# One PSUM bank instead of two for the running output sums of a recurrent layer

## The chip, the cores and the metric

The kernel runs on one core of one Trainium2 chip. The metric is the device time of one execution in microseconds, the median of several runs.

## The reference, cut to what matters

The model is a small image transformer: patch embedding of 32 images with 64 tokens each, width 256, then four pairs of a mixing layer and a feed-forward layer, each followed by a layer norm. The change lies in the second mixing layer (the delta rule), a recurrence over the 64 tokens of each image, for 16 heads of size 16:

```
q = silu(x @ Wq); k = silu(x @ Wk), normed; v = x @ Wv      # heads of 16
beta = 2 * sigmoid(x @ Wbet); a = sigmoid(x @ Wf)
def step(S, inp):                     # one token; S is 16 x 16 for each image and head
    Sd = a * S
    u  = vt - k . Sd
    Sn = Sd + beta * outer(k, u)
    o  = q . Sn
    return Sn, o
o = scan over 64 tokens
o = o * rsqrt(mean(o * o, over a head) + 1e-6) * norm_w
return o @ Wo
```

## The kernel before, in words

The program is written by hand: each engine has its own list of instructions, carried out in order, and the engines wait for each other by counting semaphores. `delta_layer` holds five such lists, one for each engine. A step of the recurrence is one `t` of `for t in range(TOK)` with `TOK = 64`. 512 chains (32 images by 16 heads) lie on 128 partitions in 4 groups; they are worked on as two halves, `h = 0` and `h = 1`, of two groups each. The state `S` stands in PSUM twice (banks 0 and 1, banks 2 and 3) and changes place at each step.

In step `t`, for each half in turn:

- VectorE multiplies the state by the key (L1640, `prod`, waits for `state{h}`), sums it up with the value (L1643, `u`), and makes the outer product (L1645, `outer`).
- ScalarE fades the state into its other place (L1542, two instructions for each half, waits for `prod_made{h}`), places the next value (L1508), which raises `faded{h}`, and copies the state to SBUF (`copy_out`, L1513). After both halves it copies the output of three steps ago from PSUM to SBUF (`store_out(t - 3)`, L1517), which raises `o_made`.
- TensorE adds the outer product to the faded state (`add_outer`, L1422, waits for `faded{h}` and `outer_made{h}`, raises `state{h}`), and then does one half of `sum_folded(t - 2)` (L1431): four of the eight matmuls by an identity that sum the folded products of state and query into `o_sum`. The order on TensorE in a step is thus `add_outer(t, 0)`, first half of `sum_folded(t - 2)`, `add_outer(t, 1)`, second half of `sum_folded(t - 2)`. The profile counts two matmuls for each fp32 matmul of the program.
- GpSimd multiplies the copied state by the query (L1697) and folds the product once (L1700, raises `qs_folded`).

In steps 22, 40 and 58 ScalarE squares a chunk of finished outputs (`square_out`, L1523), and in steps 24 to 26, 42 to 44 and 60 to 62 TensorE sums these squares over a head (`sum_squares`, L1440) at the end of the step. When its 64 steps are over, VectorE turns the sums of squares into means (`mean_square`, L1623), takes the last product (L1652, waits for both halves of the last state), and norms the outputs.

The lines of TensorE that the change touches are these:

```
if h == 0:
    pe.wait_ge(sem("qs_folded"), t + 1)
    if t > 1:
        pe.wait_ge(sem("o_made"), t - 1)
```

`o_made` at `t - 1` says that the copy of `sum_folded(t - 2)` is over, so that its bank may be written again.

Of the kernel before, what the change touches and what calls it, by code (L numbers as in the profile page):

```python
# [31 lines left out]
HD = D // HEADS  # L32
# [16 lines left out]
CG = 4  # L49
# [55 lines left out]
def transposes(pe, out, src, ident, chunks):  # L105

    for c in range(chunks):
        ins = pe.transpose(out[:, c, :], src[:, c * P:(c + 1) * P], ident)  # L108
    return ins
# [1009 lines left out]
def vit_rest(nc, io, banks, H, ident, ident_bf, minus_half, const, const_in, scores_all, top, which, gate, xn_rows,  # L1119
# [4 lines left out]
    with ExitStack() as ctx:  # L1124
# [42 lines left out]
        with ExitStack() as work:  # L1167
# [3 lines left out]
            with ExitStack() as buffers:  # L1171
                experts = expert_layer(nc, buffers, work_sem, io, banks, ident, const, const_in, scores_all, top, which, gate,
                                       xn_rows, token_rows, lambda sp: [load(sp) for load in loads])
            delta = delta_layer(nc, work_sem, io, banks, H, ident, minus_half, token_rows, gate, chains, rates, front,
                                delta_chain_buffers(nc, work), experts["all_sent"],
                                [sem(f"stored_o{g}") for g in range(CG)], first_loads,
# [52 lines left out]
CUTS = (0, 18, 36, 54)  # L1229
CHUNKS_O = len(CUTS) - 1  # L1230
# [31 lines left out]
def delta_layer(nc, sem, io, banks, H, ident, minus_half, token_rows, gate, chains, rates, front, chain, all_sent,  # L1262
# [15 lines left out]
    q, k, v, o = (chain[n] for n in "qkvo")  # L1278
# [4 lines left out]
    def by_state(ap):  # L1283
        return ap.rearrange("p (g v k) -> p g v k", g=CG, v=HD)
# [8 lines left out]
    products = [by_state(front["ys"][:, 2 * i:2 * i + 2, :, :].rearrange("p n k d -> p (n k d)")) for i in range(2)]  # L1293

    def state(b):
        return banks[:, b:b + 2, :].rearrange("p b (g v k) -> p (b g) v k", v=HD, k=HD)

    S = [state(0), state(2)]
    o_sum = [banks[:, b, 0:CG * HD].rearrange("p (g v) -> p g v", g=CG) for b in (5, 7)]
    u = banks[:, 4, 0:CG * HD].rearrange("p (g v) -> p g v", g=CG)  # L1300
    halves = [slice(2 * h, 2 * h + 2) for h in range(2)]
    outs = [chains[n].rearrange("g (b h) (d t) -> g h d b t", h=HEADS, d=HD) for n in "qkv"]

    def o_n2(n):
        return banks[:, 6, CG * CUTS[n]:CG * CUTS[n + 1]].rearrange("p (g t) -> p g t", g=CG)

    def chunk_squares(n):
        return squares[:, :, 0:CG * (CUTS[n + 1] - CUTS[n])]

    def turned_bank(t):  # L1310
        return banks[:, t % 2, 0:D].rearrange("p (c n) -> p c n", c=DC)

    def rate_bank():
        return banks[0:2 * HEADS, 1, :]

    def ticks(steps, last):
        for tick in range(last):
            for lag, per, count, step in steps:
                if tick >= lag and (tick - lag) % per == 0 and (tick - lag) // per < count:
                    step((tick - lag) // per)  # L1320
# [51 lines left out]
    def tensor(pe):  # L1372
        def turn(t):
            if t >= 2:
                pe.wait_ge(sem("xT_copied"), t - 1)
            if t % NT == 1 and t > NT:
                pe.wait_ge(sem("rate_made"), t // NT)
            pe.wait_ge(sem("ln_done"), t + 1)
            transposes(pe, turned_bank(t), H[:, t, :], ident[:, :], DC).then_inc(sem("xT_made"), 1)

        def project(first):
            def step(g):
                pe.wait_ge(sem("xT_copied"), NT * g + NT)
                for m in (first, first + 1):
                    if g:
                        pe.wait_ge(sem(f"made{m}"), g)
                    for c in range(DC):
                        ins = pe.matmul(banks[:, 2 + m, :], w[:, c, m * P:(m + 1) * P], xT[g % 2][:, c, :],
                                        start=(c == 0), stop=(c == 1))
                    ins.then_inc(sem(f"sums{m}"), 1)  # L1390
            return step

        def project_half(half, pieces):
            at = slice(half * NT // 2 * P, (half + 1) * NT // 2 * P)
            pe.wait_ge(sem("xT_copied"), (half + 1) * NT // 2)
            for m in pieces:
                for c in range(DC):
                    ins = pe.matmul(banks[:, 2 + m, at], w[:, c, m * P:(m + 1) * P], xT[0][:, c, at],
                                    start=(c == 0), stop=(c == 1), skip_group_check=True)
                if half:  # L1400
                    ins.then_inc(sem(f"sums{m}"), 1)

        def first_half(_):
            project_half(0, (2, 3, 4, 5, 0, 1))

        def second_half(first):
            def step(g):
                if g:
                    project(first)(g)
                else:  # L1410
                    project_half(1, (first, first + 1))
            return step

        def rate_sums(g):
            for c in range(DC):
                ins = pe.matmul(rate_bank(), w_rate[:, c, :], xT[g % 2][:, c, :], start=(c == 0), stop=(c == 1))
            ins.then_inc(sem("rate_sums"), 1)

        def add_outer(t, h):
            pe.wait_ge(sem(f"faded{h}"), t + 1)  # L1420
            pe.wait_ge(sem(f"outer_made{h}"), t + 1)
            pe.matmul(S[(t + 1) % 2][:, halves[h], :, :], ident[:, :], outer[:, halves[h], :, :], start=False,  # L1422
                      stop=True, skip_group_check=True).then_inc(sem(f"state{h}"), 1)

        def sum_folded(t, h):
            if h == 0:
                pe.wait_ge(sem("qs_folded"), t + 1)
                if t > 1:
                    pe.wait_ge(sem("o_made"), t - 1)
            for n in range(FOLDED // 2 * h, FOLDED // 2 * (h + 1)):  # L1430
                ins = pe.matmul(o_sum[t % 2], ident[:, :], products[t % 2][:, :, :, n], start=(n == 0),  # L1431
                                stop=(n == FOLDED - 1))
            if h:
                ins.then_inc(sem("o_folded"), 1)

        def sum_squares(n, part):
            if part == 0:
                pe.wait_ge(sem("o_squared"), n + 1)
            for d in range(*SUM_PARTS[part]):
                ins = pe.matmul(o_n2(n), ident[:, :], chunk_squares(n)[:, d, :]  # L1440
                                .rearrange("p (g t) -> p g t", g=CG), start=(d == 0), stop=(d == HD - 1))
            if part == len(SUM_PARTS) - 1:
                ins.then_inc(sem("o_summed"), 1)

        pe.wait_ge(sem("weights"), 32)
        ticks([(1, 1, T, turn), (3, 1, 1, first_half), (5, 4, CG, second_half(2)), (5, 4, CG, rate_sums),
               (6, 4, CG, second_half(4)), (7, 4, CG, second_half(0))], T + 4)
        pe.wait_ge(sem("zeroed"), 1)
        pe.wait_ge(sem("rate_made"), CG)
        pe.wait_ge(sem("made0"), CG)  # L1450
        pe.wait_ge(sem("made1"), CG)
        for b in (1, 0):
            for h in range(2):
                ins = pe.matmul(banks[:, 2 * b + h, :], ident[:, :], zeros, start=True, stop=True)
                if b == 0:
                    ins.then_inc(sem(f"state{h}"), 1)
        for t in range(TOK):
            for h in range(2):
                add_outer(t, h)
                if t >= 2:  # L1460
                    sum_folded(t - 2, h)
            for n in range(CHUNKS_O):
                if 0 <= t - CUTS[n + 1] - 6 < len(SUM_PARTS):
                    sum_squares(n, t - CUTS[n + 1] - 6)
        for h in range(2):
            sum_folded(TOK - 2, h)

    def scalar(act):
# [38 lines left out]
        def place_values(t, h):  # L1507
            return act.copy(prod[:, halves[h], :, HD], v[:, halves[h], :, t])  # L1508
# [5 lines left out]

        def store_out(t):
            act.wait_ge(sem("o_folded"), t + 1)
            act.copy(o[:, :, :, t], o_sum[t % 2]).then_inc(sem("o_made"), 1)  # L1517

        def square_out(n):
            act.wait_ge(sem("o_made"), CUTS[n + 1])  # L1520
# [15 lines left out]
        for t in range(TOK):  # L1536
            for h in range(2):
# [3 lines left out]
                for g in (2 * h, 2 * h + 1):  # L1541
                    ins = act.activation(S[(t + 1) % 2][:, g, :, :].rearrange("p v k -> p (v k)"),  # L1542
                                         S[t % 2][:, g, :, :].rearrange("p v k -> p (v k)"), ACT.Copy,
                                         scale=rate[:, g, 1, t:t + 1])
                if t + 1 < TOK:
                    act.wait_ge(sem(f"u_made{h}"), t + 1)
                    ins = place_values(t + 1, h)
# [5 lines left out]
            for n in range(CHUNKS_O):  # L1553
                if t == CUTS[n + 1] + 4:
                    square_out(n)
        store_out(TOK - 3)
        store_out(TOK - 2)
        act.wait_ge(sem("o_made"), TOK - 1)
# [8 lines left out]
    def vector(dve):  # L1567
# [51 lines left out]
                                        bcast(f[:, 0, g % 2, :], 1, HD), ALU.mult))  # L1619

        def mean_square(n):
            dve.wait_ge(sem("o_summed"), CHUNKS_O)
            once.mark(dve.tensor_scalar(n2[:, :, CUTS[n]:CUTS[n + 1]], o_n2(n), 1.0 / HD, 1e-6, ALU.mult, ALU.add))  # L1623

        for t in range(T):
# [1101 lines left out]
```

## Time and profile before

| | |
|---|---|
| median of 3 runs | 1378.83 us (1377.03 to 1380.33) |
| the profiled execution | 1378.83 us, its span 1377.2 us |
| busy share of the span | TensorE 84%, VectorE 58%, ScalarE 43%, GpSimd 38% |
| the recurrence | from 659.9 us to 934 us of the span |
| a step of it | 4.17 us |

The busy shares are averages over stages with different limits. The change touches the recurrence alone, so the rows further down are those of that stretch. In a row of the order of time, the first number is the start in microseconds from the start of the span, the second the time that the piece took, then come engine, line and operation; brackets at the end give the idle time of the engine ahead of it and what ended it. Pieces of one kind that follow each other are drawn together as one row (x8). An instruction can start before the one ahead of it on its engine is over, since each has a part that overlaps.

### The profile page before, as it was taken

To read this page: it belongs to the slowest core of one execution; us is meant where nothing else is said; L and a number is where in the kernel's file an instruction comes from. 1 tells how busy PE (TensorE), PEld (TensorE's weight loads), DVE (VectorE), ACT (ScalarE), POOL (GpSimd) and SP (SyncE) were. 2 spreads that over 40 slices of the span, in tenths; PEclk is the share of its full clock that TensorE was granted. 3 is DMA by queue.
4 is the path that set the end of the run, shared out by engine and by line. 5 is a ranking of instruction groups with operands and counts; after the bars stand their busy time and mean duration, and the time that the engine had idled before them with its cause. 6 is when DMAs were issued, how large, how long until landed. Compare 5 with 4: busy or idle time off the path is not lost. (4 is left out here: it accounts for less than half of the span.)

```text
span 1377.2 us, 24939 instructions
## 1 busy us (share of the span) xinstructions
PE 1162.9 (84%) x9227; PEld 893.3 (65%) x9227; DVE 803.7 (58%) x1850; ACT 587.3 (43%) x1468; POOL 521.5 (38%) x565
## 2 busy tenths in 40 slices
PE   6999985699999999688689999994899999777854
PEld 4666663598999999543355656563677777655533
DVE  3666665321212121465899999994576776422886
ACT  2445542211121212155677777771244444334554
POOL 0111111232333323343688888882121222020657
PEclk9999996799999999899899999996899999878975
DMA  4111100799888887388000000002000040037601
GB/s 138 44 47 37 43 13 12 290 333 374 318 331 315 331 313 291 105 205 217 5 1 1 1 1 1 1 1 80 10 12 9 13 188 1 1 117 249 184 19 58
DMA packets 83353, 162.26 MB, mean 118 GB/s; under 512 B 44128, under 2 KB 62176, under 8 KB 77216
## 3 DMA queue, kind: packets, MB, share of 16 engines
q1 hardware_dynamic: 55536, 111.23, 23.6%
q0 software_dynamic: 10512, 45.10, 8.6%
q10 hardware_dynamic: 17184, 4.33, 1.5%
q8 instruction: 75, 1.23, 0.4%
q14 instruction: 46, 0.38, 0.1%
HBM read 134.28 MB, written 26.35 MB: 117 GB/s over the span
## 5 line engine op out<-in xcount | busy, mean ns | idle before, releaser
L922 PE MATMUL banks<-rowsT,w_up 128*128 128x128 f32 x1716 | 199.4, 276 | 0.0
L922 PEld LDWEIGHTS banks<-rowsT,w_up 128*128 128x128 f32 x1716 | 196.3, 193 | 0.1
L1431 PEld LDWEIGHTS banks<-ys,ident 128*128 128x128 f32 x1008 | 127.7, 191 | 99.8 <-POOL ys L1700 65.8
L1697 POOL TENSOR_TENSOR ys<-xT_d,q_by_time 128x1024 f32<-128x1024 f32 x63 | 149.2, 2368 | 42.6 <-ACT xT_d L1513 42.6
L1431 PE MATMUL banks<-ys,ident 128*128 128x64 f32 x1008 | 136.3, 291 | 21.8 <-POOL ys L1700 21.7
L1422 PE MATMUL banks<-made,ident 128*128 128x512 f32 x256 | 136.9, 617 | 14.5 <-DVE made L1645 14.4
L1542 ACT ACTIVATE banks<-banks,rate 128x256 f32<-128x256 f32 x256 | 104.0, 444 | 69.1 <-DVE made L1640 68.7
L936 PE MATMUL banks<-w_down,hT 128*128 128x256 f32 x468 | 107.5, 379 | 0.6 <-DVE res L1101 0.6
L1091 DVE TENSOR_TENSOR hT<-banks,silu 64x128 f32<-64x128 f32 x39 | 11.0, 283 | 165.6 <-ACT silu L979 165.6
L1643 DVE TENSOR_REDUCE banks<-made 128x32 f32<-128x544 f32 x128 | 93.2, 728 | 4.4
L864 POOL DMA_DIRECT2D w_down<-in_down_w x39 | 22.8, 585 | 186.5 <-PE banks L936 178.4
L936 PEld LDWEIGHTS banks<-w_down,hT 128*128 128x128 f32 x468 | 85.9, 190 | 11.0 <-issue 1.0
L1842 POOL TENSOR_TENSOR agg_b<-agg_b,minus_half 128x1 f32<-128x1 f32 x48 | 28.5, 593 | 170.0 <-DVE agg_b L2060 168.9
L1640 DVE TENSOR_TENSOR made<-banks,ka 128x512 f32<-128x512 f32 x128 | 87.6, 684 | 6.5 <-PE banks L1422 3.9
L1645 DVE TENSOR_TENSOR made<-kb,banks 128x512 f32<-128x512 f32 x128 | 88.0, 687 | 4.4
L1700 POOL TENSOR_TENSOR ys<-ys 128x512 f32<-128x512 f32 x63 | 79.3, 1258 | 4.9
L969 ACT COPY rowsT<-banks 128x256 f32<-128x256 f32 x39 | 14.5, 373 | 146.6 <-PE banks L108 146.6
L1513 ACT COPY xT_d<-banks 128x512 f32<-128x512 f32 x126 | 73.2, 581 | 0.0
L1101 DVE COPY res<-banks 128x256 f32<-128x256 f32 x39 | 16.6, 425 | 75.2 <-PE banks L936 75.2
L462 PE MATMUL banks<-w_tok,patches 128*128 128x256 f32 x192 | 51.2, 405 | 7.1 <-DMA patches<-in_patches 7.1
L2460 POOL TENSOR_TENSOR agg<-agg,minus_half 128x1 f32<-128x1 f32 x48 | 31.5, 657 | 60.6 <-DVE agg L2513 60.5
L454 POOL TENSOR_TENSOR ss<-ss,minus_half 128x1 f32<-128x1 f32 x16 | 8.8, 549 | 117.0 <-DVE ss L712 117.0
(313 smaller groups left out, 2350.5 us busy)
## 6 DMA issues: line engine op xcount, KB each, us to landing
w_up<-in_up_w SPq DMA_DIRECT2D x39, 1408.0 KB
w_down<-in_down_w POOLq DMA_DIRECT2D x39, 768.0 KB, 5.6
inter<-res_x SPq DMA_DIRECT2D x16, 512.0 KB, 3.1
back<-inter SPq DMA_DIRECT2D x15, 512.0 KB, 4.2
patches<-in_patches SPq DMA_DIRECT2D x16, 384.0 KB, 3.3
f<-in_f SPq DMA_DIRECT2D x6, 1024.0 KB, 10.7
ys<-token_rows SPq DMA_DIRECT2D x16, 256.0 KB, 2.8
xn_rows<-xn_all SPq DMA_DIRECT2D x16, 128.0 KB, 1.7
```

The costliest lines, as they stand in the source:

```text
L462: ins = pe.matmul(X, patches[t % SLOTS_IN][:, c, :], w_tok[:, c, :], start=(c == 0), stop=(c == PC - 1), skip_group_check=True)
L922: ins = pe.matmul(out[:, m * P:(m + 1) * P], w[:, c, m * P:(m + 1) * P], x[:, c, :], start=(c == 0), stop=(c == 1))
L936: ins = pe.matmul(Y, hT[j % 2][:, c, :], w_down[j % DEEP][:, c, :], start=(c == 0), stop=(c == FULL))
L1422: pe.matmul(S[(t + 1) % 2][:, halves[h], :, :], ident[:, :], outer[:, halves[h], :, :], start=False, stop=True, skip_group_check=True).the ...
L1431: ins = pe.matmul(o_sum[t % 2], ident[:, :], products[t % 2][:, :, :, n], start=(n == 0), stop=(n == FOLDED - 1))
L1513: act.copy(Sc[n % 2][:, halves[h], :, :], S[n % 2][:, halves[h], :, :]).then_inc(sem("state_copied"), 1)
L1542: ins = act.activation(S[(t + 1) % 2][:, g, :, :].rearrange("p v k -> p (v k)"), S[t % 2][:, g, :, :].rearrange("p v k -> p (v k)"), ACT.Copy,
L1640: dve.tensor_tensor(prod[:, at, :, 0:HD], S[t % 2][:, at, :, :], bcast(ka[:, t, at, :], 2, HD), ALU.mult).then_inc(sem(f"prod_made{h}"), 1)
L1643: dve.tensor_reduce(u[:, at, :], prod[:, at, :, :], AX.X, ALU.add).then_inc(sem(f"u_made{h}"), 1)
L1645: dve.tensor_tensor(outer[:, at, :, :], bcast(kb[:, t, at, :], 2, HD), bcast(u[:, at, :], 3, HD), ALU.mult).then_inc(sem(f"outer_made{h}"), 1)
L1697: pool.tensor_tensor(qs[:, :, :, :], Sc[(t + 1) % 2][:, :, :, :], bcast(qt[:, t, :, :], 2, HD), ALU.mult).then_inc(sem("qs_made"), 1)
L1700: pool.tensor_tensor(qs[:, :, :, 0:FOLDED], qs[:, :, :, 0:FOLDED], qs[:, :, :, FOLDED:2 * FOLDED], ALU.add).then_inc(sem("qs_folded"), 1)
```

## The change

The two places of `o_sum` (banks 5 and 7, taken in turn) become one (bank 5). With one place, TensorE may begin `sum_folded(t)` only when the copy of `sum_folded(t - 1)` is over: it waits for `o_made` at `t`, from `t = 1` on. The sums of squares of the third chunk move from bank 6 to the freed bank 7, and VectorE waits at each chunk's mean for that chunk's sum alone, no longer for all three; the first two chunks are still in one bank.

```
-    o_sum = [banks[:, b, 0:CG * HD].rearrange("p (g v) -> p g v", g=CG) for b in (5, 7)]
+    o_sum = banks[:, 5, 0:CG * HD].rearrange("p (g v) -> p g v", g=CG)
...
     def o_n2(n):
-        return banks[:, 6, CG * CUTS[n]:CG * CUTS[n + 1]].rearrange("p (g t) -> p g t", g=CG)
+        return banks[:, 6 + n // 2, CG * CUTS[n]:CG * CUTS[n + 1]].rearrange("p (g t) -> p g t", g=CG)
...
             if h == 0:
                 pe.wait_ge(sem("qs_folded"), t + 1)
-                if t > 1:
-                    pe.wait_ge(sem("o_made"), t - 1)
+                if t:
+                    pe.wait_ge(sem("o_made"), t)
             for n in range(FOLDED // 2 * h, FOLDED // 2 * (h + 1)):
-                ins = pe.matmul(o_sum[t % 2], ident[:, :], products[t % 2][:, :, :, n], start=(n == 0),
+                ins = pe.matmul(o_sum, ident[:, :], products[t % 2][:, :, :, n], start=(n == 0),
                                 stop=(n == FOLDED - 1))
...
             act.wait_ge(sem("o_folded"), t + 1)
-            act.copy(o[:, :, :, t], o_sum[t % 2]).then_inc(sem("o_made"), 1)
+            act.copy(o[:, :, :, t], o_sum).then_inc(sem("o_made"), 1)
...
         def mean_square(n):
-            dve.wait_ge(sem("o_summed"), CHUNKS_O)
+            dve.wait_ge(sem("o_summed"), n + 1)
```

## Rows read from the trace of the kernel before

**Rows 1.** Groups by line of the whole run: busy us, mean ns | idle before, releasers.

```profile
L1640 DVE TENSOR_TENSOR made<-banks,ka 128x512 f32<-128x512 f32 x128 | 87.6, 684 | 6.5 <-PE banks L1422 3.9 <-ACT made L1508 2.5
```

**Rows 2.** Stretches: length, busy us (x instructions) of each engine, granted TensorE clock, DMA.

```profile
core 0: us, PE busy (x) PEld busy (x) DVE busy (x) ACT busy (x) POOL busy (x), PEclk, DMA share, GB/s
662.00:666.00 4.00, 3.70 (x4) 1.01 (x4) 3.72 (x7) 1.94 (x7) 0.00 (x0) 0.53 0.00 0
666.00:670.00 4.00, 2.32 (x5) 0.60 (x4) 3.86 (x7) 2.82 (x8) 1.22 (x1) 1.00 0.00 0
...
680.00:700.00 20.00, 18.00 (x97) 11.88 (x97) 19.34 (x30) 15.53 (x45) 17.34 (x10) 1.00 0.01 1
```

**Rows 3.** Order of time over one step and the start of the next.

```profile
699.81 0.68 DVE L1640 TENSOR_TENSOR made<-banks,ka 128x512 f32<-128x512 f32 x1
...
700.37 1.26 POOL L1700 TENSOR_TENSOR ys<-ys 128x512 f32<-128x512 f32 x1
...
700.53 0.81 ACT L1542 ACTIVATE banks<-banks,rate 128x256 f32<-128x256 f32 x2 [0.59 <-DVE made L1640]
...
701.44 0.58 ACT L1513 COPY xT_d<-banks 128x512 f32<-128x512 f32 x1
...
701.68 1.14 PE L1431 MATMUL banks<-ys,ident 128*128 128x64 f32 x8 [0.41 <-POOL ys L1700]
701.89 0.68 DVE L1640 TENSOR_TENSOR made<-banks,ka 128x512 f32<-128x512 f32 x1
701.91 0.28 ACT L1517 COPY chain_o<-banks 128x64 f32<-128x64 f32 x1
...
702.64 1.06 PE L1422 MATMUL banks<-made,ident 128*128 128x512 f32 x2
...
703.54 1.04 PE L1431 MATMUL banks<-ys,ident 128*128 128x64 f32 x8
...
703.98 0.68 DVE L1640 TENSOR_TENSOR made<-banks,ka 128x512 f32<-128x512 f32 x1
...
704.40 1.05 PE L1422 MATMUL banks<-made,ident 128*128 128x512 f32 x2
```

**Rows 4.** Order of time in steps 24 and 25, where squares are summed.

```profile
766.97 1.48 PE L1440 MATMUL banks<-w_delta,ident 128*128 128x72 f32 x12
...
768.29 1.07 PE L1422 MATMUL banks<-made,ident 128*128 128x512 f32 x2
...
769.40 0.69 DVE L1640 TENSOR_TENSOR made<-banks,ka 128x512 f32<-128x512 f32 x1 [0.69 <-PE banks L1422]
...
774.02 0.69 DVE L1640 TENSOR_TENSOR made<-banks,ka 128x512 f32<-128x512 f32 x1 [0.36 <-PE banks L1422]
```

**Rows 5.** Order of time ahead of the recurrence: ScalarE releases TensorE's weight load.

```profile
599.72 0.60 ACT L1471 ACTIVATE H<-H,shift_d,agg_d 128x256 f32<-128x256 f32 x1 [1.53 <-issue]
...
600.43 0.20 PEld L108 LDWEIGHTS banks<-ident,H 128*128 128x128 f32 x2 [3.18 <-issue]
```

**Rows 6.** Order of time: VectorE's half 1 in step 3, then the recurrence's end.

```profile
674.77 0.68 DVE L1640 TENSOR_TENSOR made<-banks,ka 128x512 f32<-128x512 f32 x1
...
929.66 0.68 DVE L1640 TENSOR_TENSOR made<-banks,ka 128x512 f32<-128x512 f32 x1
...
931.59 0.28 ACT L1517 COPY chain_o<-banks 128x64 f32<-128x64 f32 x1
931.75 0.36 DVE L1623 TENSOR_SCALAR n<-banks 128x72 f32<-128x72 f32 x2
...
931.99 1.04 PE L1431 MATMUL banks<-ys,ident 128*128 128x64 f32 x8
...
934.01 1.23 DVE L1652 TENSOR_TENSOR made<-banks,q_by_time 128x1024 f32<-128x1024 f32 x1 [1.90 <-PE banks L1422]
...
934.82 0.28 ACT L1517 COPY chain_o<-banks 128x64 f32<-128x64 f32 x1 [2.95 <-PE banks L1431]
...
935.53 2.03 PE L1431 MATMUL banks<-ys,ident 128*128 128x64 f32 x16 [0.75 <-POOL ys L1700]
```

## The prediction

> **What bounds the kernel now.** I read four views. The groups by line say who waits. VectorE's state product (L1640) runs 128 times, twice a step, and in the whole recurrence it stands idle for 6.5 us only [rows 1]. The stretches say the same: between 680 and 700 us VectorE is busy for 19.34 of 20.00 us, TensorE for 18.00, GpSimd for 17.34, ScalarE for 15.53 [rows 2]. So the recurrence is bound by VectorE, but three engines follow closely, and any wait in a loop that comes back to VectorE needs little to pass it. The order of time gives that loop [rows 3]: the product of half 1 starts at 699.81, the product of half 0 of the next step at 701.89 (2.08 later), that of half 1 again at 703.98. One step is thus 703.98 - 699.81 = 4.17 us, with no gap on VectorE.
>
> What the reader is to see next is TensorE's place in that step. The first half of `sum_folded` (L1431) starts at 701.68, with a wait that ends on GpSimd's fold (700.37 + 1.26 = 701.63). Behind it in the same list stands `add_outer(t, 1)` (L1422), which starts at 702.64 and ends at 703.70. Its result is what VectorE's product at 703.98 needs. So that product has 703.98 - 703.70 = 0.28 us to spare, a little less after the handing over.
>
> **The change part by part.** *The new wait.* It replaces the wait for the copy of two sums ago by a wait for the copy of the last sum. The first half of `sum_folded(t - 2)` in step t now needs `store_out(t - 3)`, which is the last thing that ScalarE does in the same step t. ScalarE's list up to there hangs on the product of half 1: fade at 700.53 (released by L1640, as the bracket says), value, state copy at 701.44, output copy at 701.91 to 702.19 [rows 3]. That is 702.19 - 699.81 = 2.38 us behind the product of half 1. Before, TensorE's half sum had started 0.51 us ahead of the end of this copy.
>
> So a new loop closes, all of it inside one step: product of half 1, ScalarE up to the end of its output copy, half a sum on TensorE, `add_outer(t, 1)`, next product of half 1. Its length:
> - product start to the copy's end: 2.38 us [rows 3];
> - ScalarE's end to TensorE's start: no row of the recurrence has it. The nearest is ahead of it, where an activation ends at 599.72 + 0.60 = 600.32 and the weight load starts at 600.43: 0.11 us [rows 5]. The lower bound is the handing over from GpSimd, 701.68 - 701.63 = 0.05 us. For an upper bound I take 0.22, 0.11 for each of the two waits that stand ahead of this matmul, should they be handed over one after the other. I take 0.11, since it is the same pair of engines;
> - half a sum, from its start to the start of `add_outer`: 702.64 - 701.68 = 0.96 us [rows 3];
> - `add_outer` to VectorE's product where VectorE does wait for it: 769.40 - 768.29 = 1.11 us [rows 4].
>
> The sum is 2.38 + 0.11 + 0.96 + 1.11 = 4.56 us against 4.17, so 0.39 us more a step; with the ends of the second term it is 0.33 to 0.50.
>
> How many steps? The wait is there from `sum_folded(1)` in step 3 to step 63. It delays the product of half 1 of steps 4 to 63, which is 60 periods: from 674.77 to 929.66 us [rows 6]. 60 x 0.39 = 23.4 us.
>
> *What is late next.* Behind the waiting half sum on TensorE stand `add_outer(t, 1)`, the second half sum and the next `add_outer(t + 1, 0)`. The starts follow each other by 0.96, 0.90 (703.54 - 702.64) and 0.86 us (704.40 - 703.54) [rows 3]. So half 0's product of step t + 2 could start 2.38 + 0.11 + 0.96 + 0.90 + 0.86 + 1.11 = 6.32 us behind half 1's of step t. VectorE's own order gets there at 4.56 + 2.08 = 6.64. This second loop stays hidden by 0.32 us. GpSimd is later by the same 0.39 a step as all others, and its fold now ends about 0.9 us ahead of TensorE's need; that is cover, no cost.
>
> *Nine steps with sums of squares.* Before, they already delayed half 0's product, by 0.69 us in the first step of a burst and by 0.36 in the next ones [rows 4]; all such idle is 3.9 us over eight places [rows 1]. The first adds 1.32 us to TensorE (768.29 - 766.97), the others about 1.1. Carrying the starts above through a burst by hand, half 0's product comes 7.64 instead of 6.64 us behind, 1.0 late, but half 1's new loop is then no longer the latest. After three such steps the burst has cost about 1.0 us over 3 x 4.56, where it cost 1.4 over 3 x 4.17. So two bursts give back 0.4 us each; with the last, cut off by the end, the three give back 1.1. A few tenths that the steps with squares and copies on ScalarE cost before disappear in the same way (60 steps of 4.17 plus 3.9 are 254.1 us, the rows give 254.89), 0.7 us.
>
> *The end.* In step 63 there is no value to place, so the output copy ends at 931.59 + 0.28 = 931.87, and TensorE's half sum started at 931.99 anyway, behind the squares [rows 6]. The new wait costs 0 to 0.2 us there. The last sum starts at 935.53, released by GpSimd, and the copy it would now wait for ends at 934.82 + 0.28 = 935.10: nothing.
>
> *The means of squares.* VectorE's two means ran at 931.75, right at the end of its last step, and it then stood idle for 1.90 us until the last state [rows 6]. Waiting for fewer chunks can't move what follows; should the means start later, that idle covers it. The moved bank changes no instruction. Both at nothing; a gain is excluded beyond the 0.36 us of their own time.
>
> Sum: 23.4 - 1.1 - 0.7 + 0.2 = 21.8, so 22 us. The profiled execution took 1378.83 us (span 1377.2), which is also the median of the runs, so 1378.8 + 22 = 1401 us. All that follows the recurrence shifts as a block.
>
> **The rivals.** *The wait is hidden (not slower).* If ScalarE's copy ended ahead of GpSimd's fold, the time would stay 1379. It decides at the loop's length: it would have to be 0.39 us shorter, so the copy's end 0.39 us earlier than it is. For it: ends of matmuls are modelled. Against it: start to start, the rows leave no doubt of the order, and VectorE waited as soon as squares came between. Here the copy's end stands behind the start of the next sum, so the trace speaks against it. Chance 0.04, with the case that ScalarE runs ahead by a way I don't see.
>
> *Both halves late.* If the hand-overs or the matmuls behind a wait are longer than in the rows, the second loop (two half sums in a row) passes VectorE too. It decides when TensorE's part grows by more than 0.32 us a step. At 0.6 to 0.9 us a step instead of 0.39 the time is 1378.8 + 60 x 0.6 to 0.9 = 1415 to 1433. Chance 0.07.
>
> *The clock falls.* TensorE will idle about 0.8 us a step where it idled 0.4. Were the granted clock at its lower level, 1.2 instead of 2.4 GHz, the four matmul groups of a step (0.96 + 0.90 + 0.86 and about 0.9, 3.6 us) would take up to 7.2, which alone is 3 us more a step, or 180 us: 1560; a tenth of the stretch like that would give 18 us more, 1420. Against it: between 666 and 670 us TensorE was busy for 2.32 of 4.00 us and the granted clock was 1.00, where before, at 662 to 666, it had been 0.53 [rows 2]. The new loop keeps it busier than that. The Trainium skill, same page, section "A second HAM failure mode: psum-queue depth-cycling", reports a kernel whose short idles between groups of matmuls made the clock go up and down; by that rule it would be this rival, and the row at 666 us speaks against it. Chance 0.03.
>
> *Faster.* Only the means or fewer alternations could do it, for 0.36 us at most. Chance under 0.01.
>
> **How the numbers follow.** A measurement of this kernel can tell some 0.2% (2.8 us) from no change. My forecast has 0.86, the wait hidden 0.04, both halves 0.07, the clock 0.03. The ends of the hand-over give 60 x 0.33 - 1.6 = 18 us and 60 x 0.50 - 1.6 = 28 us, so 1397 to 1407. The other terms, all from starts and ends of single pieces, may be off by another 0.07 us a step together, which is 4 us, so I set 1393 to 1412; the rest, about 0.16, lies outside. Slower by over 0.2%: 0.95; within 0.2%: 0.04; faster: 0.01.
>
> **What would show it.** A step of 4.5 to 4.6 us; on VectorE an idle of 0.3 to 0.4 us ahead of half 1's product only, released by L1422; TensorE's first half sum released by ScalarE's L1517, no longer by GpSimd's fold, about 0.1 us behind its end; the granted clock at 1.00; nothing changed ahead of 674 us and behind the recurrence. I am wrong if the half sum still starts on the fold, if half 0's product waits in ordinary steps as well, or if ScalarE's chain of 2.38 us changes its length.

## The result, and the profile after

The changed kernel takes 1398.78 us (median of 4 runs, 1390.93 to 1405.37), the kernel before took 1377.93 us (4 runs, 1376.82 to 1380.33). The medians of these few runs differ by 20.9 us. The ratio is 1.0162, with a 95% interval of 1.0135 to 1.0188, which is 22 us slower (0.0162 x 1377.93 = 22.3). The forecast was 1401 us, 22 us slower.

The groups by line of the kernel after show who waits now:

```profile
L1431 PE MATMUL banks<-ys,ident 128*128 128x64 f32 x1008 | 135.0, 289 | 44.7 <-ACT chain_o L1517 43.5 <-POOL ys L1700 1.1
L1640 DVE TENSOR_TENSOR made<-banks,ka 128x512 f32<-128x512 f32 x128 | 87.9, 687 | 23.6 <-PE banks L1422 20.9 <-POOL kb L1678 2.5
```

VectorE's state product idled for 3.9 us behind `add_outer` (L1422) in [rows 1] and idles for 20.9 us now; and TensorE's folded sum (L1431), which GpSimd's fold released in [rows 3], is released by ScalarE's output copy (L1517), for 43.5 us. The order of time over one step after shows the loop whole:

```profile
717.99 0.69 DVE L1640 TENSOR_TENSOR made<-banks,ka 128x512 f32<-128x512 f32 x1 [0.31 <-PE banks L1422]
718.16 1.27 POOL L1700 TENSOR_TENSOR ys<-ys 128x512 f32<-128x512 f32 x1
...
718.72 0.81 ACT L1542 ACTIVATE banks<-banks,rate 128x256 f32<-128x256 f32 x2 [0.99 <-DVE made L1640]
...
719.63 0.58 ACT L1513 COPY xT_d<-banks 128x512 f32<-128x512 f32 x1
720.09 0.68 DVE L1640 TENSOR_TENSOR made<-banks,ka 128x512 f32<-128x512 f32 x1
720.11 0.28 ACT L1517 COPY chain_o<-banks 128x64 f32<-128x64 f32 x1
...
720.50 0.97 PEld L1431 LDWEIGHTS banks<-ys,ident 128*128 128x128 f32 x8 [1.62 <-issue]
720.52 1.11 PE L1431 MATMUL banks<-ys,ident 128*128 128x64 f32 x8 [0.82 <-ACT chain_o L1517]
...
721.46 1.06 PE L1422 MATMUL banks<-made,ident 128*128 128x512 f32 x2
...
722.35 1.04 PE L1431 MATMUL banks<-ys,ident 128*128 128x64 f32 x8
...
722.55 0.69 DVE L1640 TENSOR_TENSOR made<-banks,ka 128x512 f32<-128x512 f32 x1 [0.30 <-PE banks L1422]
```

From one product of half 1 to the next it is 722.55 - 717.99 = 4.56 us, where [rows 3] had 4.17. The product's idle in the rows is 0.30 us, not 0.39. Before, each product started 0.09 us ahead of the end of the outer product in front of it: 701.89 in [rows 3], against 701.29 + 0.69 = 701.98 in this row of the kernel before.

```profile
701.29 0.69 DVE L1645 TENSOR_TENSOR made<-kb,banks 128x512 f32<-128x512 f32 x1
```

This overlap is gone as well for a product that waits. The product of half 0 (720.09) has no idle at all. The stretches show that the granted clock stayed at full speed (1.00 in each stretch of 20 us from 680 to 960 us), with TensorE at 16.18 of 20 us instead of 18.00 in [rows 2]:

```profile
core 0: us, PE busy (x) PEld busy (x) DVE busy (x) ACT busy (x) POOL busy (x), PEclk, DMA share, GB/s
...
720.00:740.00 20.00, 16.18 (x89) 11.05 (x90) 18.16 (x28) 13.98 (x42) 15.98 (x9) 1.00 0.00 1
```

In a burst of squares (steps 24 and 25), half 0's product is the one that waits, and half 1's is not late, as the order of time after says:

```profile
781.85 0.69 DVE L1640 TENSOR_TENSOR made<-banks,ka 128x512 f32<-128x512 f32 x1 [0.30 <-PE banks L1422]
...
783.83 1.07 PE L1422 MATMUL banks<-made,ident 128*128 128x512 f32 x2
...
784.94 0.69 DVE L1640 TENSOR_TENSOR made<-banks,ka 128x512 f32<-128x512 f32 x1 [0.92 <-PE banks L1422]
...
787.03 0.68 DVE L1640 TENSOR_TENSOR made<-banks,ka 128x512 f32<-128x512 f32 x1
...
796.54 0.68 DVE L1640 TENSOR_TENSOR made<-banks,ka 128x512 f32<-128x512 f32 x1
```

The three steps of this burst take 796.54 - 781.85 = 14.69 us from one product of half 1 to another. The same three steps of the kernel before take 780.74 - 766.55 = 14.19 us:

```profile
766.55 0.68 DVE L1640 TENSOR_TENSOR made<-banks,ka 128x512 f32<-128x512 f32 x1
...
780.74 0.68 DVE L1640 TENSOR_TENSOR made<-banks,ka 128x512 f32<-128x512 f32 x1
```

And at the ends of the recurrence, first half 1's product of step 3 and then the last two steps:

```profile
681.47 0.68 DVE L1640 TENSOR_TENSOR made<-banks,ka 128x512 f32<-128x512 f32 x1
...
954.64 1.07 PE L1422 MATMUL banks<-made,ident 128*128 128x512 f32 x2
...
955.33 0.27 ACT L1517 COPY chain_o<-banks 128x64 f32<-128x64 f32 x1
...
955.74 1.11 PE L1431 MATMUL banks<-ys,ident 128*128 128x64 f32 x8
...
957.84 0.68 DVE L1640 TENSOR_TENSOR made<-banks,ka 128x512 f32<-128x512 f32 x1
...
958.43 1.26 PE L1440 MATMUL banks<-w_delta,ident 128*128 128x72 f32 x10
...
959.76 0.29 ACT L1517 COPY chain_o<-banks 128x64 f32<-128x64 f32 x1
...
960.44 1.04 PE L1431 MATMUL banks<-ys,ident 128*128 128x64 f32 x8
...
962.46 1.22 DVE L1652 TENSOR_TENSOR made<-banks,q_by_time 128x1024 f32<-128x1024 f32 x1 [2.17 <-PE banks L1422]
```

The 60 periods took 957.84 - 681.47 = 276.37 us, against 254.89 in [rows 6]: 21.5 us. From there to the last product it is 4.62 us against 4.35.

**A yardstick free of the rest.** The time of a run moves by some 10 us with what lies ahead of the recurrence and behind it: the first state product starts at 656.50 us in one profile and at 666.64 in another, and in two profiles of the changed kernel the part behind the last product takes 441.7 and 436.7 us. The recurrence itself hardly moves. Measured from the first state product (L1640) to the last (L1652) and to the last mean of squares behind it (L1658; some kernels have these lines a few numbers further down), the profiles give, in us:

| kernel | first to last product | first product to last mean |
|---|---|---|
| before | 274.08 | 278.74 |
| after | 295.82 | 300.20 |
| after, once more | 296.03 | 300.42 |
| only the wait | 295.85 | 300.23 |
| output copy earlier | 274.68 | 279.45 |
| both `add_outer` first | 274.81 | 280.87 |
| after, two copies | 310.38 | 315.19 |
| before, two copies | 274.16 | 279.07 |
| before, squares spread | 271.43 | 274.99 |
| copy earlier, squares spread | 270.87 | 275.87 |
| the same, means wait for all | 272.31 | 275.83 |

The change costs 295.82 - 274.08 = 21.7 us by the first column, which is what was measured on the whole. The profiled execution of after took 1405.84 us, 7.1 us above the median, and its first product comes 6.7 us later than in the kernel before.

### The profile page after: what moved, and what is told of

Its sections match the earlier page's. It is cut to its first block and busy times, and to the rows that moved or that the text cites. A ratio compares the mean times of both kernels' runs of the same rounds, so it can differ in the third digit from the quotient of the medians.

```text
span 1404.2 us, 24940 instructions
## 1 busy us (share of the span) xinstructions
PE 1163.6 (83%) x9227; PEld 896.1 (64%) x9227; DVE 807.8 (58%) x1850; ACT 586.9 (42%) x1468; POOL 521.8 (37%) x565
## 5 line engine op out<-in xcount | busy, mean ns | idle before, releaser
L1431 PEld LDWEIGHTS banks<-ys,ident 128*128 128x128 f32 x1008 | 127.3, 191 | 122.3 <-issue 118.3
L922 PE MATMUL banks<-rowsT,w_up 128*128 128x128 f32 x1716 | 202.5, 279 | 0.2 <-DMA w_up<-in_up_w 0.2
L922 PEld LDWEIGHTS banks<-rowsT,w_up 128*128 128x128 f32 x1716 | 199.3, 196 | 0.4 <-DMA w_up<-in_up_w 0.4
L1431 PE MATMUL banks<-ys,ident 128*128 128x64 f32 x1008 | 135.0, 289 | 44.7 <-ACT chain_o L1517 43.5
L1422 PE MATMUL banks<-made,ident 128*128 128x512 f32 x256 | 136.8, 616 | 14.6 <-DVE made L1645 14.5
L1640 DVE TENSOR_TENSOR made<-banks,ka 128x512 f32<-128x512 f32 x128 | 87.9, 687 | 23.6 <-PE banks L1422 20.9
```

The costliest lines, as they stand in the source:

```text
L922: ins = pe.matmul(out[:, m * P:(m + 1) * P], w[:, c, m * P:(m + 1) * P], x[:, c, :], start=(c == 0), stop=(c == 1))
L1431: ins = pe.matmul(o_sum, ident[:, :], products[t % 2][:, :, :, n], start=(n == 0), stop=(n == FOLDED - 1))
L1640: dve.tensor_tensor(prod[:, at, :, 0:HD], S[t % 2][:, at, :, :], bcast(ka[:, t, at, :], 2, HD), ALU.mult).then_inc(sem(f"prod_made{h}"), 1)
```

## The experiments

**The changed kernel once more.** No edit.

> The changed kernel once more, unchanged, to see how far its time goes from run to run and where: the four runs so far lie between 1391 and 1405 us. Theory: the recurrence is 295 to 296.5 us in every profile, and what differs lies in the stages ahead of it, which are full of transfers. Rival: the recurrence itself differs by several us from run to run.

Measured: 1398.57 us (5 runs, 1395.74 to 1403.17), ratio 1.0156 (1.0133 to 1.0180); the recurrence 296.03 us, 0.2 from the first profile of it. The two profiled executions are 10 us apart (1405.84 and 1395.74 us), so the spread between runs is not the recurrence's. The yardstick holds.

**Only the wait.** The kernel before, with the two banks kept:

```
-                if t > 1:
-                    pe.wait_ge(sem("o_made"), t - 1)
+                if t:
+                    pe.wait_ge(sem("o_made"), t)
```

> Two banks for the sums, the third chunk of squares and the means of squares as in the kernel before; only TensorE's wait is changed, from the copy of two sums ago to the copy of the last one. Theory (the new wait closes a loop of 4.56 us through ScalarE's output copy): the same as the changed kernel, a step of 4.56 us, the recurrence from the first to the last state product (274.1 us before, 295.9 after) at 295 to 297 us, the whole 20 to 24 us above the kernel before. Rival (sharing one bank, or the moved squares, cost something by themselves): less than that, under 290 us, the rest being the bank's.

Measured: 1400.90 us, ratio 1.0159 (1.0141 to 1.0178); the recurrence 295.85 us. The groups by line of this kernel:

```profile
L1640 DVE TENSOR_TENSOR made<-banks,ka 128x512 f32<-128x512 f32 x128 | 88.0, 688 | 23.4 <-PE banks L1422 20.7 <-POOL kb L1678 2.5
```

20.7 us of idle behind `add_outer`, as in the changed kernel. The single bank, the moved squares and the means' waits, which this kernel lacks, account for nothing that can be seen: 295.82 and 296.03 us with them, 295.85 without.

**The output copy ahead of the state copy.** The changed kernel, with ScalarE's list changed:

```
                 ins.then_inc(sem(f"faded{h}"), 1)
+                if h and t >= 3:
+                    store_out(t - 3)
                 if t:
                     copy_out(t, h)
-            if t >= 3:
-                store_out(t - 3)
```

> The changed kernel (one bank, the new wait), with ScalarE's output copy moved ahead of the state copy of half 1 in the same step. Theory: the loop loses the 0.47 us between the start of the state copy and that of the output copy, 4.56 - 0.47 = 4.09 us, below VectorE's 4.17, so VectorE binds again: a step of 4.17 to 4.20 us, the recurrence at 274 to 277 us, the whole within 3 us of the kernel before. Rival (one bank costs by itself, whatever the place of the copy): stays at 290 us or more. A second rival: GpSimd, which waits for the delayed state copy, becomes the bound; then a step is 4.25 to 4.4 and GpSimd's fold releases TensorE.

Measured: 1378.80 us, ratio 1.0006 (0.9984 to 1.0029); the recurrence 274.68 us. The order of time shows a step of 705.43 - 701.26 = 4.17 us, and TensorE released by GpSimd again:

```profile
700.80 0.27 ACT L1517 COPY chain_o<-banks 128x64 f32<-128x64 f32 x1
700.91 0.59 ACT L1513 COPY xT_d<-banks 128x512 f32<-128x512 f32 x1
...
701.21 1.11 PE L1431 MATMUL banks<-ys,ident 128*128 128x64 f32 x8 [0.43 <-POOL ys L1700]
701.26 0.68 DVE L1640 TENSOR_TENSOR made<-banks,ka 128x512 f32<-128x512 f32 x1
...
703.35 0.69 DVE L1640 TENSOR_TENSOR made<-banks,ka 128x512 f32<-128x512 f32 x1
...
705.38 1.11 PE L1431 MATMUL banks<-ys,ident 128*128 128x64 f32 x8 [0.43 <-POOL ys L1700]
705.43 0.69 DVE L1640 TENSOR_TENSOR made<-banks,ka 128x512 f32<-128x512 f32 x1
```

One bank is enough when the copy out of it stands early. The margin is small. The copy now ends at 701.07, 0.14 us ahead of TensorE's start, which is about the hand-over of 0.13 us seen in the changed kernel (720.39 to 720.52); so the copy may still be the last that TensorE waits for, although the profile names GpSimd. By the expectation's own sum the loop has 4.17 - 4.09 = 0.08 us to spare. TensorE's first half sum now starts 705.38 - 703.35 = 2.03 us behind half 1's product, where it was 701.68 - 699.81 = 1.87 in [rows 3]. In part this is the fold, which ends 1.93 us behind that product (704.02 + 1.26 = 705.28) where it ended 1.82 behind it, since the state copy now stands behind the output copy. How much of it is the wait was not told apart. Ordinary steps do not feel it, but the first late product of each burst of squares idles 0.82 us where it idled 0.69 in [rows 4], and three times 0.13 is most of the 0.6 us by which this recurrence is longer than before.

**Both `add_outer` ahead of the sum.** The changed kernel, with TensorE's list changed:

```
             for h in range(2):
                 add_outer(t, h)
+            for h in range(2):
                 if t >= 2:
                     sum_folded(t - 2, h)
```

> The changed kernel (one bank, the new wait), with TensorE doing both halves' add_outer ahead of the whole folded sum. Theory: what costs is not the wait but add_outer of half 1 queued behind it. With it ahead, ordinary steps fall back to 4.17 us; the whole sum now stands ahead of the next add_outer of half 0, with some 0.15 us to spare, so the nine steps with squares cost about 1 us each instead of 0.4: the recurrence at 275 to 281 us, the whole 0 to 6 us above the kernel before. Rival (the wait costs wherever it stands): 290 us or more.

Measured: 1379.20 us, ratio 1.0001 (0.9987 to 1.0015); the recurrence 274.81 us, just under the 275 to 281 that was expected. The wait still stands in the list, but TensorE comes to it when it is over: in an ordinary step the copy ends at 744.61 + 0.27 = 744.88 and the sum starts at 745.74, behind `add_outer`. Ordinary steps take 4.17 us, and the price went to the steps with squares, as the order of time of this kernel shows, first an ordinary step and then step 24 (1.09 us of idle, against 0.69 in [rows 4]):

```profile
744.61 0.27 ACT L1518 COPY chain_o<-banks 128x64 f32<-128x64 f32 x1
...
745.74 1.93 PE L1431 MATMUL banks<-ys,ident 128*128 128x64 f32 x16
...
764.18 1.49 PE L1440 MATMUL banks<-w_delta,ident 128*128 128x72 f32 x12
765.51 1.93 PE L1422 MATMUL banks<-made,ident 128*128 128x512 f32 x4
766.62 0.69 DVE L1641 TENSOR_TENSOR made<-banks,ka 128x512 f32<-128x512 f32 x1 [1.09 <-PE banks L1422]
```

Only the first late product of each burst paid the expected 1 us; the other two idled 0.36 and 0.42 us, where it was 0.36 before. The second column of the table has another 1.4 us that the first has not: the last output sum comes later with this order, and the last mean waits for it.

**Two copies, in the changed kernel and in the kernel before.** The same edit in both (in the kernel before with its bank in turn; `scratch` stands for a part of `tmp`):

```
             act.wait_ge(sem("o_folded"), t + 1)
+            act.copy(scratch, o_sum).then_inc(sem("extra"), 1)
+            act.wait_ge(sem("extra"), t + 1)
             act.copy(o[:, :, :, t], o_sum).then_inc(sem("o_made"), 1)
```

> The changed kernel, with one more copy of the same size (128x64, into a scratch place) on ScalarE ahead of each output copy, and the output copy waits for it. Theory (ScalarE's chain up to the output copy lies in the loop that sets the step): each step grows by the whole of it, 0.28 us and a hand-over, some 0.3 to 0.35, so 4.86 to 4.9 us a step; 60 steps give 18 to 21 us over the changed kernel, the recurrence at 313 to 317 us. Rival (the step is set elsewhere, by VectorE or GpSimd, and the wait only looks long): under 5 us.

> The kernel before (two banks), with the same additional copy ahead of each output copy. Theory: the output copy is on no loop there and ScalarE stands idle for 0.4 to 0.6 us ahead of each fade, so nearly nothing: the recurrence at 274 to 276 us. Rival (ScalarE is close to full and an additional copy costs by itself): 5 to 20 us more, which would also stand in the run with the changed kernel.

Measured: in the changed kernel 1411.24 us, ratio 1.0232 (1.0207 to 1.0256), the recurrence 310.38 us; in the kernel before 1379.28 us, ratio 1.0011 (0.9994 to 1.0029), the recurrence 274.16 us. So a copy that costs 0.1 us in all where it lies on no loop costs 310.38 - 295.82 = 14.6 us where it does. The rival fell; but the size was missed as well, 14.6 us instead of 18 to 21. The order of time of the changed kernel with two copies says why:

```profile
699.58 0.69 DVE L1643 TENSOR_TENSOR made<-banks,ka 128x512 f32<-128x512 f32 x1 [0.55 <-PE banks L1422]
...
701.70 0.22 ACT L1517 COPY rn_tmp<-banks 128x64 f32<-128x64 f32 x1
...
701.95 0.27 ACT L1520 COPY chain_o<-banks 128x64 f32<-128x64 f32 x1
...
704.39 0.69 DVE L1643 TENSOR_TENSOR made<-banks,ka 128x512 f32<-128x512 f32 x1 [0.54 <-PE banks L1422]
```

A step is 704.39 - 699.58 = 4.81 us, 0.25 more, and 0.25 us is what lies between the starts of the two copies. I had added a whole duration of the other copy (0.28) and a hand-over; the inserted copy takes 0.22, and the second starts 0.03 behind it.

**Squares spread over six steps.** The kernel before, with the sums of a chunk of squares in six parts instead of three, and the last chunk squared two steps earlier:

```
-SUM_PARTS = ((0, 6), (6, 11), (11, HD))
+SUM_PARTS = ((0, 3), (3, 6), (6, 9), (9, 12), (12, 14), (14, HD))
+SQUARED, SUMMED = (22, 40, 56), (24, 42, 58)
...
-                if 0 <= t - CUTS[n + 1] - 6 < len(SUM_PARTS):
-                    sum_squares(n, t - CUTS[n + 1] - 6)
+                if 0 <= t - SUMMED[n] < len(SUM_PARTS):
+                    sum_squares(n, t - SUMMED[n])
...
-                if t == CUTS[n + 1] + 4:
+                if t == SQUARED[n]:
```

> The kernel before, with the sums of squares of each chunk spread over six steps of two or three sums instead of three steps of five or six; the last chunk is squared at step 56 and summed from step 58. If TensorE has about 0.5 us a step to spare ahead of half 0's product, as the rows of before say, the 3.9 us of VectorE's idle behind it go: the recurrence at 270 to 271.5 us, the whole 2.5 to 4 us (0.2 to 0.3%) below the kernel before. Rival (TensorE is already full): no gain, the idle is the same and only spread.

Measured: 1373.59 us against 1378.62 (12 and 29 runs), ratio 0.9968 (0.9946 to 0.9990); 271.43 us in the first column, 2.7 less, and 274.99 in the second, 3.8 less. The recurrence is as expected; the whole gained 0.32% by the ratio, a little more than the 0.2 to 0.3% expected. This version beats both kernels. The groups by line of it have no idle behind `add_outer` at all:

```profile
L1641 DVE TENSOR_TENSOR made<-banks,ka 128x512 f32<-128x512 f32 x128 | 87.6, 684 | 2.8 <-POOL kb L1679 2.5
```

**The spread squares with one bank, and the means' wait alone.** The changed kernel with the earlier copy and the spread squares; and the same with this one line as before:

```
-            dve.wait_ge(sem("o_summed"), n + 1)
+            dve.wait_ge(sem("o_summed"), CHUNKS_O)
```

> The changed kernel (one bank, the new wait, third chunk of squares in the freed bank, each mean waiting for its own chunk), with ScalarE's output copy ahead of the state copy of half 1 and the squares spread over six steps. Theory: the output copy costs nothing there, the spread squares take the 4 us of idle away, and at the end VectorE's first two means no longer wait for the last chunk's sum (in the spread kernel with two banks VectorE idled 2.99 us there, and its last product started at 932.38 where the last state was ready at about 929.70 + 1.11 = 930.8): the recurrence at 269.5 to 271 us, the whole 0.3 to 0.5% below the kernel before. Rival (TensorE has no spare time left with one bank): idle behind add_outer comes back, 272 us or more.

> The same, but VectorE waits at the first mean for all three chunks, as in the kernel before. Theory: only this wait gives the last 1.5 us, so the recurrence is 1 to 1.6 us longer than in early_spread, 271 to 272.5 us, with about 3 us of idle on VectorE ahead of the first mean. Rival (the wait per chunk is worth nothing, as in the changed kernel): the same as early_spread.

Measured: 1375.02 us, ratio 0.9986 (0.9966 to 1.0007), and 1377.66 us, ratio 0.9984 (0.9963 to 1.0004). Neither can be told from no change; the expected 0.3 to 0.5% is at the edge of the first interval or outside it. The recurrence is as expected up to the last product: 270.87 us, and 272.31 with the wait for all chunks. That gain of 1.44 us is given back within 5 us. The order of time of the first kernel:

```profile
927.85 0.37 DVE L1624 TENSOR_SCALAR n<-banks 128x72 f32<-128x72 f32 x2
...
929.89 1.23 DVE L1653 TENSOR_TENSOR made<-banks,q_by_time 128x1024 f32<-128x1024 f32 x1 [1.68 <-PE banks L1423]
...
934.89 1.27 DVE L1659 TENSOR_REDUCE n<-made 128x40 f32<-128x640 f32 x1 [2.38 <-ACT made L1561]
```

and of the second:

```profile
933.66 0.37 DVE L1624 TENSOR_SCALAR n<-banks 128x72 f32<-128x72 f32 x2 [3.18 <-PE banks L1441]
933.95 1.22 DVE L1653 TENSOR_TENSOR made<-banks,q_by_time 128x1024 f32<-128x1024 f32 x1
...
937.47 1.27 DVE L1659 TENSOR_REDUCE n<-made 128x40 f32<-128x640 f32 x1 [0.90 <-ACT made L1561]
```

The idle moves from the first mean (3.18 us) to the last mean (2.38 instead of 0.90 us), which waits for ScalarE's last square, and that for the last output sum. The last means come 275.87 and 275.83 us behind the first product: no difference. Against the spread squares with two banks (274.99) both are 0.9 us later. The traces say where: in six of the steps with squares, half 1's products follow each other by 4.40 to 4.42 us, where they follow by 4.25 to 4.29 with two banks (in the first of them 770.16 - 765.76 = 4.40 us with one bank, 772.08 - 767.79 = 4.29 with two). So the one bank with the early copy is not quite free: TensorE, which in the run with the earlier copy starts its half sum 0.16 us later than with two banks, is late for half 0's product in these steps, though in no ordinary one.

## Why the prediction was right, and where its terms were off

**The loop.** Shown. The terms were 2.38 + 0.11 + 0.96 + 1.11 = 4.56 us. In the rows after they are 720.39 - 717.99 = 2.40, 720.52 - 720.39 = 0.13, 721.46 - 720.52 = 0.94 and 722.55 - 721.46 = 1.09, in all 4.56. That the sum is exact to the hundredth is in part luck: each term was off by 0.02 us, two up and two down. The hand-over from ScalarE to TensorE, for which the recurrence had no row, was taken from a row of a weight load ahead of it. In the rows after, the weight load too starts 0.11 us behind the copy (720.50); the matmul, from which the next term counts, starts 0.02 later. That it is this loop was shown by four runs: the wait alone gives the whole loss, shortening the loop takes the loss away, taking `add_outer` from behind the wait takes it away as well, and lengthening it by 0.25 us a step is paid in every ordinary step, while the same copy off the loop costs 0.1 us in all.

**The sum.** 60 steps of 0.39 less 1.1 and 0.7 were to give 21.6 us; the rows give 276.37 - 254.89 = 21.5. In the burst the first product of half 0 came 784.94 - 781.85 = 3.09 us behind half 1's, 1.01 late, where I had 1.0. The burst cost 14.69 - 3 x 4.56 = 1.0 us after, as forecast, but 14.19 - 3 x 4.17 = 1.7 us before, where I had 1.4. I had added up idle alone, and each of the eight products that waited had also lost the overlap of 0.09 us, 0.7 us in all. So the 0.7 us that I took as a few tenths from squares and copies on ScalarE was this overlap. The amount was right, since it was read off as a remainder; the reason was not.

**The end** was off in its mechanism and small in size. I had named the output copy as the possible cost of 0 to 0.2 us; it was 4.62 - 4.35 = 0.27 us, and step 63's copy was not its cause: it ended at 960.05, and TensorE's half sum started at 960.44, behind the squares and `add_outer`. TensorE came to the squares of step 62 at 0.59 us behind VectorE's product (958.43 - 957.84), where it had been 929.98 - 929.66 = 0.32 before. The rows of the kernel before are these:

```profile
926.46 1.07 PE L1422 MATMUL banks<-made,ident 128*128 128x512 f32 x2
...
927.37 1.04 PE L1431 MATMUL banks<-ys,ident 128*128 128x64 f32 x8
...
929.98 1.26 PE L1440 MATMUL banks<-w_delta,ident 128*128 128x72 f32 x10
```

The new wait had acted one step earlier than I had looked. In step 62 the half sum used to start 0.91 us behind `add_outer` (927.37 - 926.46), without a wait. Now it starts 1.10 us behind (955.74 - 954.64), 0.14 us after the copy's end at 955.60. VectorE's next product did not feel it, but the squares and all behind them did.

**What hides.** The second loop stayed hidden, as forecast: half 0's product has no idle in ordinary steps. GpSimd's fold ended at 718.16 + 1.27 = 719.43, 1.1 us ahead of TensorE's start (forecast 0.9). The means of squares cost and gained nothing in the change, and the last pair of runs shows what hides them: the last output sum.

**The rivals.** The hidden wait, both halves late, and the clock all fell. TensorE idled 0.82 us a step and the granted clock stayed at 1.00. The Trainium skill's account in "TensorE: Matmul & The Clock Gate", section "HAM oscillation — how this bites in real kernels", that PSUM double-buffering gave no further gain in one kernel, does not carry over: here giving it up cost 22 us. Nearer to this case is the Trainium skill's page "Perfetto Trace Analysis", section "Matmuls", by which independent groups of matmuls should go round several PSUM banks so that the copying out of one overlaps the next. The trace agrees (21.7 us), but the run with the earlier copy, at 0.6 us above the kernel before in the recurrence, shows that the bank is only one of the ways to keep the copy out of the loop.

**Ahead of the recurrence** the profile was to be unchanged. The profiled execution had its first product 6.7 us later, the second profile of the same kernel 1.4 us later, and between these two profiles the part behind the recurrence differs by 5.1 us, though I had forecast no change there either. This is the spread of these parts from run to run. Two of the four runs behind the median (1390.93 to 1405.37 us) lie more than 6 us from it, so part of the closeness of 1398.78 to 1401 us is luck; the 21.7 us in the recurrence is the firmer test.

## What to carry to other kernels

When a buffer is halved, don't ask how busy the engines are, but follow the new wait round: from the engine that waits, to what is queued behind it, to the bound engine, and back to what the awaited copy itself hangs on. If that closes a loop, add up its start-to-start times and compare them with the present step; 0.39 us a step was foreseeable to a few hundredths. Before spending a second buffer, see whether the copy can move up in its engine's list or the urgent work can move ahead of the waiting one: both gave 21 of the 22 us back with one bank, up to the last product.

## What the runs showed that was not expected

The time of a run moved by up to 12 us with nothing changed (1371.94 to 1383.51 us in 29 runs of the kernel before), while the length of the recurrence agreed to 0.2 us in the profiles of the three executions that share the loop of 4.56 us (295.82, 296.03 and 295.85 us). A small change in a stage is better read there than from a handful of whole times.

A semaphore wait between two instructions of ScalarE itself added little: the copy at 701.70 took 0.22 us and the one that waited for it started at 701.95, 0.03 us behind its end. That does not make it free. In the run with the earlier copy, the output copy at 700.80 took 0.27 us and the next instruction, which did not wait for it, started at 700.91, 0.16 us ahead of its end. The instructions behind are not the same, so the price of the wait itself is not shown.
